# Attention with routed experts: the eight probability-value products of a phase in four groups instead of seven

### Which function is being tuned?

```python
q = apply_rope((x @ Wq).reshape(B, T, 2 * H, HD))      # B 8, T 512, H 16, HD 4
k = apply_rope((x @ Wk).reshape(B, T, 2 * KVH, HD))    # KVH 8, each used by two query heads
attn1 = causal_attn(q1, k1, vcat, HD ** -0.5)          # softmax over the keys, v of 8 columns
attn2 = causal_attn(q2, k2, vcat, HD ** -0.5)
attn = attn1 - lambda_full * attn2
attn = attn / sqrt(mean(attn * attn) + 1e-6) * rms_w * (1.0 - LAMBDA_INIT)
x = layernorm(x + attn.reshape(B, T, 128) @ Wo)
route = softmax(x @ router_w + router_b)               # 8 experts, the best one is taken
y = (silu(x @ w1[e][:, :512]) * (x @ w1[e][:, 512:])) @ w2[e]
x = layernorm(x + y * max(route))
```

### What was edited?

The two tables that say behind which step each of the eight products stands. Before, the products are in seven places of a phase: behind steps 3, 5, 6, 7 and 8 one each, and of the pair before one behind step 0 and two behind step 1. After, they are in four places: one behind step 3, two behind step 5, two behind step 7, and three behind step 1. The order of the products, their operands, the order of the score units and the uses, and all waits stay as they are.

```diff
 STEPS = [(0, 1), (2, 3), (3, 2), (4, 5), (5, 4), (6, 7), (7, 6), (8, 8)]
-PV_AT = {3: [0], 5: [1], 6: [2], 7: [3], 8: [4]}
-PV_TAIL_AT = {0: [5], 1: [6, 7]}
+PV_AT = {3: [0], 5: [1, 2], 7: [3, 4]}
+PV_TAIL_AT = {1: [5, 6, 7]}
 NPV = len(STEPS)
```

### What does the profiler show before the change?

The page is one execution under the profiler, slowest core; times in us unless marked ns, Lnnn a source line. Parts: engine busy times, 40 slices in busy tenths (PEclk is TensorE's granted clock), DMA queues, the critical chain, the costliest instruction groups (busy, mean ns, idle before and its releaser), DMA issues.

```text
span 728.6 us, 18918 instructions
## 1 busy us (share of the span) xinstructions
PE 616.6 (85%) x6850; PEld 342.6 (47%) x6850; DVE 541.4 (74%) x1302; ACT 425.4 (58%) x873; POOL 393.4 (54%) x576
## 2 busy tenths in 40 slices
PE   3227869998999999998999999999996995999990
PEld 1102323443444344444444444444444784899980
DVE  5336767887889889988888987999944877466660
ACT  1100657776877777776787777788784361344340
POOL 6024431653567657766656764730844076577764
PEclk9655989999999999999999999999999998899995
DMA  3781673664474367367547536633116454465530
GB/s 117 251 265 34 201 226 108 200 225 119 146 258 142 103 216 240 103 201 228 143 133 249 156 105 210 223 106 92 31 34 240 155 167 138 120 211 192 181 116 22
DMA packets 73364, 116.68 MB, mean 160 GB/s; under 512 B 20028, under 2 KB 43068, under 8 KB 72988
## 3 DMA queue, kind: packets, MB, share of 16 engines
q1 hardware_dynamic: 64080, 89.13, 39.1%
q0 software_dynamic: 5808, 23.24, 9.6%
q10 hardware_dynamic: 3384, 3.12, 1.3%
HBM read 71.77 MB, written 47.27 MB: 163 GB/s over the span
## 4 chain that ended last, share of the span: by engine, by line
PE 66%; DVE 16%; issue 5%; DMA 4%; ACT 3%; SPq 2%; POOL 2%; POOLq 0%; ACTq 0%; DVEq 0%
PE bank L678 18%; PE bank L806 10%; DVE mr L1336 6%; PE bank L590 4%; PE bank L818 4%; PE bank L608 4%; PE bank L635 3%; PE bank L599 3%; PE bank L626 3%; PE bank L617 3%; PE bank L686 2%; ACT work L878 2%; PE bank L689 2%; PE bank L715 2%; PE bank L695 2%
## 5 line engine op out<-in xcount | busy, mean ns | idle before, releaser
L1336 DVE TENSOR_REDUCE mr<-bank 128x8 f32<-128x512 f32 x576 | 356.3, 682 | 83.2 <-PE bank L608 61.8
L878 ACT ACTIVATE work<-bank 128x512 f32<-128x512 f32 x576 | 313.1, 599 | 89.2 <-PE bank L635 67.2
L678 PE MATMUL bank<-work,v_aug 128*32 128x512 f32 (+7 forms) x2048 | 171.7, 419 | 0.0
L608 PE MATMUL bank<-rows 64*128 64x384 bf16 (+7 forms) x512 | 142.7, 291 | 0.0
L599 PE MATMUL bank<-rows 64*128 64x128 bf16 (+7 forms) x512 | 141.6, 294 | 0.0
L635 PE MATMUL bank<-qd,kz 64*128 64x384 bf16 (+7 forms) x512 | 137.5, 284 | 0.0
L626 PE MATMUL bank<-qd,kz 64*128 64x128 bf16 (+7 forms) x512 | 134.6, 284 | 0.0
L590 PE MATMUL bank<-bits 64*128 64x128 bf16 x448 | 100.2, 226 | 15.2 <-DVE mr L1336 11.6
L617 PE MATMUL bank<-bits 64*128 64x128 bf16 x448 | 98.0, 224 | 4.7 <-ACT work L878 3.8
L590 PEld LDWEIGHTS bank<-bits 64*128 64x128 bf16 x448 | 41.7, 94 | 124.7 <-DVE mr L1336 112.3
L806 PE MATMUL bank<-xr,rows 128*128 128x256 f32 x368 | 86.9, 391 | 6.8 <-issue 5.3
(11 more groups left out here) (176 smaller groups left out, 991.3 us busy)
## 6 DMA issues: line engine op xcount, KB each, us to landing
qk_apart<-apart SPq DMA_DIRECT2D x96, 256.0 KB, 3.1
rows<-qk_apart SPq DMA_DIRECT2D x64, 192.0 KB
kz<-qk_apart SPq DMA_DIRECT2D x64, 192.0 KB
qk_parts<-parts SPq DMA_DIRECT2D x90, 128.0 KB, 2.7
qd<-qk_parts SPq DMA_DIRECT2D x64, 96.0 KB
rows<-qk_parts SPq DMA_DIRECT2D x62, 96.0 KB
xt_s<-in_xT SPq DMA_DIRECT2D x8, 512.0 KB, 4.1
x_sorted<-in_c_pad SPq DMA_DIRECT2D x9, 390.0 KB, 4.5
```

The costliest lines, as they stand in the source:

```text
L608: pe.matmul(bk[:, wa:T], qz[lo:lo + L, kv, i - 1].rearrange("p j l -> p (j l)"), kd[lo:lo + L, kv, 0:T - wa], start=False, stop=True, skip ...
L678: m = pe.matmul(pv_b[32 * t:32 * t + 32, L * kb:T], v_aug[:, vb, kv + v, kb, :], cols, start=kb == 0, stop=True, skip_group_check=True)
L878: nc.scalar.activation(prob[:, pos, r, :], st_b[no % ST_RING][:, :], ACT.Exp, scale=HD ** -0.5).then_inc(s_sfree, 1)
L1336: V.tensor_reduce(mr[:, s % 2, u % 2, i, i:i + NB], nat_b[no % NAT_RING][:, :].rearrange("p (n t) -> p n t", t=L), AX.X, ALU.max)\
```

### What were the times without the change?

| | before |
|---|---|
| time, median of 3 runs | 732.77 us (730.56 to 733.7) |
| profiled execution, its own time | 730.41 us |
| its span | 728.6 us |
| granted TensorE clock, mean | 0.939 |
| TensorE busy (matmul) | 616.6 us, 85% |
| VectorE busy | 541.4 us, 74% |
| ScalarE busy | 425.4 us, 58% |
| GpSimd busy | 393.4 us, 54% |
| chain of work that ended last | PE 66%, DVE 16%, issue 5%, DMA 4% |

### Did it help?

The edit cost 0.59% of the run time.

| | before | four groups |
|---|---|---|
| time, median (runs on the same chips) | 733.59 us | 738.2 us |
| ratio of the times, 95% interval | | 1.0059, 1.0043 to 1.0076 |
| span of the profiled execution | 728.6 us | 733.4 us |
| granted TensorE clock, mean | 0.939 | 0.940 |
| TensorE busy | 616.6 us | 618.2 us |

The change makes the kernel slower by 0.6%, 4.6 us by the medians of 34 runs each. The predicted range ended at 732.5 us. One of the runs with four groups was a slow one of 1421.3 us; the ratio leaves it out, and without it the median would be 738.03 us.

What follows compares the result with a forecast made beforehand. TensorE was taken to pace the kernel, VectorE close behind. 64 removed breaks at 0.24 us save 15.4 us, 40% (6 us) is given back, 9.5 us gained: 723 us, 8 times in 10 between 713 and 732.5 us.

Steps and rivals of the forecast that it cites:

- That TensorE paces the stretch, with VectorE close behind: Between 270 and 360 us, where the change acts, TensorE is busy 85.02 of 90 us and VectorE 80.41.
- That a removed break between a score unit and a product is worth 0.24 us: Each removed switch on TensorE saves 0.15 us of a product's fixed time and 0.09 us of drain.
- That 64 of 96 places are clean and 32 keep their break: Behind steps 0, 6 and 8 over 32 phases, another use keeps 32 breaks; 64 times 0.24 us is 15.4 us.
- That 40% would be given back, 6 us of 15.4: In steps 8, 0 and 1 the rings fill and TensorE waits for banks; 6 us lost, 9.5 us gained.
- The time of the other side: Full rings and the three-product block starving VectorE: 0.6 us in each of 32 phases, 19 us, 736 us; slower 0.10.

### Why was the prediction wrong?

It said 723 us, 713 to 732.5, faster. Measured: 738.2 us against 733.59, ratio 1.0059, slower.

**The cause.** TensorE computes score units, each into a bank of PSUM, where the matmuls of this kernel put their results; ScalarE reads them from a ring of three banks (an exponential each) and VectorE from a ring of four (a row maximum each). A phase is the work on one pair of heads, nine steps of two units for each reader. With products 4 and 5 moved away, steps 8, 0 and 1 are six units for each reader in a row. TensorE needs 0.25 to 0.28 us a unit, ScalarE 0.49 us or more an exponential and VectorE 0.62 us a maximum. From the start of step 0 to the products behind step 1 the changed kernel takes 1.93 us. With exponentials of a quarter of the columns it takes 1.62 us, and VectorE's banks end the remaining waits; with the maxima shortened as well it takes 1.16 us and there is no wait in the row. So 0.77 us in such a row is waiting for banks: 0.31 us of it goes when ScalarE alone is relieved, the other 0.46 us when VectorE is relieved too. A phase whose row is whole went from 13.89 to 14.26 us with the change; with short exponentials it was 13.21 against 13.27, with both readers short 13.21 against 12.82. The phase behind it went from 16.56 to 17.14 us, and with both readers short from 15.63 to 15.44. In these phases the sign of the change turns with the speed of the readers, which shows the waits for the rings as the cause of the longer phases.

**That TensorE paces the stretch, with VectorE close behind:** right as a share of busy time, and not enough. ScalarE's ring is named, but none of its times enters the sum, as if an engine that is busy 67.45 us in 90 could not hold up anything. Its ring is the shorter one and is the first that fills. Shortening ScalarE's work alone takes the kernel before from 731.65 to 719.55 us.

**That a removed break between a score unit and a product is worth 0.24 us:** nearly right. Where both readers are quick the two clean breaks of the phase return 0.39 us of 0.48. The page "TensorEngine Tiling (Array Packing)" of the Trainium skill, section Key Properties, says that changing the tiling mode drains the engine; the traces agree, with 0.09 us before a product and 0.15 us of fixed time in it.

**That 64 of 96 places are clean and 32 keep their break:** too many. By the tables of the kernel nothing else stands behind the removed place in 56 cases (31 behind step 0, 19 behind step 8, 6 behind step 6), which by the same price is 13.4 us and not 15.4. The other places are not worth nothing either. Where the output product follows product 4, its stretch of 0.36 us is gone and only 0.21 us came back behind step 7. Where the projection of v follows step 5, the change costs: the 64 columns of product 2, 0.11 us, now stand before the projection, and the transposes behind step 6 wait for ScalarE's copy of v, which lets them start 3.37 us after the projection in both kernels. What was removed between them is waited out; that wait went from 2.3 to 3.6 us over five places. This error of some 2 us is not what turned the sign.

**That 40% would be given back, 6 us of 15.4:** this is the step that failed. The prediction saw that the rings fill (a row of six units in 1.8 us against a VectorE that empties three) and then took a share instead of working it out. The kernel lost 4.6 us in spite of the breaks, so by the 13.4 us of clean breaks some 18 us were given back (an estimate). It can be worked out from ScalarE. With product 5 alone put back behind step 0, a row of four units found ScalarE idle: the first bank was free 0.51 us (the unit and the start) plus 0.60 us (the exponential) after the row began, 1.11 us, but the fourth unit wants to go after three units, 0.8 us. So 0.3 us or more is lost at the fourth unit even with an empty ring (0.36 us measured), more than one break of 0.24 us, and each unit behind it loses another 0.24 us (0.49 less 0.25). The six units lose about 0.8 us; the two breaks taken out of the row save 0.48. The kernel with product 5 put back took 730.89 us, no different from before (731.65); with product 4 alone put back it took 735.39 us, ratio 1.005.

**The time of the other side,** rings filled in every phase, 736 us, was the case that came true, nearly in its number. It had at most the chance of 0.10 that was given to "slower". The nearness is in part luck: it has 0.6 us lost in every phase, where the runs show 0.8 us in a row that is whole and less elsewhere. One part of its wording was not seen: the block of three products does not starve VectorE. While it runs (320.86 to 322.36 us in the changed kernel) VectorE works without a gap, from 320.17 to 323.63 us, on the banks that it has, and the block takes 1.50 us with slow and with quick readers.

**The four kinds of phase.** The phases differ by what else TensorE does in them. From step 0 to the next step 0, four successive phases took 15.39, 13.89, 16.56 and 15.23 us before (medians) and 15.17, 14.26, 17.14 and 15.09 us after; the four together lose 0.59 us. The first and the fourth gain a little: there the router or the output product behind step 8 splits the row. The second and the third, whose row is whole, lose 0.37 and 0.58 us, the third also by the projection of v. Over 31 phases 0.59 us in four is 4.6 us, the difference that was measured (an estimate, as the first and last phases are others). The four together are 0.07 us longer than before with product 5 put back, 0.40 us longer with product 4 put back, and with short exponentials 0.18 us shorter with four groups than with seven; the times go the same way where they differ clearly.

**What is left open.** That with both readers short the time itself would fall by the full sum was not shown: the runs with seven and four groups, 714.5 and 713.08 us, cannot be told apart. Three of the four kinds of phase become shorter (13.21 to 12.82, 15.63 to 15.44 and 13.48 to 13.21 us); the other contains the wait for the next pair's data and takes 15.3 to 18.7 us with seven groups and 15.8 to 17.8 us with four. A ring with more banks, which would relieve TensorE without a shorter reader, was not run.

### What carries over to other kernels?

A product placed between score units is also the time in which the other engines empty the banks; before such breaks are merged, count the units that then stand in a row. With n banks the unit n + 1 can start only when the first has been computed and read, and if that is later than n units of TensorE, the difference is the price, to be set against the break. The page "TensorEngine Tiling (Array Packing)" of the Trainium skill, section PSUM Bottleneck, tells the same of tiling, that it speeds up TensorE and not the emptying of PSUM; here 0.25 us a unit stands against 0.49 us and 0.62 us.

### What did the runs show that was not expected?

ScalarE was taken to have room, but with 128 instead of 512 columns an exponential went from 598 to 277 ns and the kernel before became 12 us faster with nothing else changed. Its steps 2 and 3 already hold a row of four units, split only by a short transpose: from the start of step 2 to the start of step 4 it then took 2.60 us instead of 3.14. A busy share of three quarters hid a queue that held TensorE up: between 60 and 540 us of the kernel before, 16 of TensorE's waits end with an exponential, with 3.3 us in which no matmul ran at all, and the units start later by more than that.
